# Moving work across three stage boundaries: the projection's last stores go into attention, biases and x are loaded by DMA in the setup, and attention's last values are closed first

**Profile.** How to read it: one execution, slowest core, us unless ns; L and a number is a source line. 1 busy time by engine, 2 the same in 40 slices (tenths; PEclk the granted TensorE clock), 3 DMA queues, 4 the chain that set the end, 5 groups by cost and what they waited for, 6 DMA issues and landing times. The chain is left out here.

```text
span 1979.2 us, 34096 instructions
## 1 busy us (share of the span) xinstructions
PE 1812.9 (92%) x12221; PEld 1300.6 (66%) x12221; DVE 1281.3 (65%) x3962; ACT 1002.7 (51%) x1810; POOL 868.8 (44%) x1329
## 2 busy tenths in 40 slices
PE   5999999977999999999999858899999999999995
PEld 3677777752444444444444448798988888988985
DVE  4566666647888888888888779455555545555553
ACT  1555555532667666666666543444444545444430
POOL 3455555553444444444444232344444444444521
PEclk9999999987999999999999869899999999999997
DMA  2266666674445454454554221233333333232366
GB/s 71 94 216 218 218 216 218 214 255 142 138 133 149 138 151 140 136 150 137 149 140 130 97 96 22 64 65 65 68 69 67 75 64 86 43 86 45 49 168 218
DMA packets 181696, 247.41 MB, mean 125 GB/s; under 512 B 29197, under 2 KB 144406, under 8 KB 175383
## 3 DMA queue, kind: packets, MB, share of 16 engines
q1 hardware_dynamic: 155604, 210.74, 34.7%
q0 software_dynamic: 24576, 33.57, 10.3%
q10 hardware_dynamic: 1348, 0.93, 0.2%
HBM read 127.20 MB, written 117.44 MB: 124 GB/s over the span
## 5 line engine op out<-in xcount | busy, mean ns | idle before, releaser
L1188 DVE CUSTOM_DVE_ANT_0 sums_seen<-s_ps,future 128x512 bf16<-128x512 f32 (+3 forms) x1024 | 451.8, 486 | 100.5 <-PE s_ps L946 93.7
L1147 ACT ACTIVATE prob<-s_ps 128x512 f32<-128x512 f32 x640 | 367.3, 604 | 238.5 <-PE s_ps L962 236.4
L1355 POOL TENSOR_SCALAR_AFFINE_SELECT prob<-prob 128x256 f32<-128x256 f32 (+1 forms) x640 | 231.1, 363 | 355.6 <-ACT prob L1147 351.5
L1511 POOL DMA_INDIRECT acc<-out,rows x128 | 202.1, 1579 | 414.2 <-DVE out L1757 404.2
L1573 PE MATMUL out_ps<-w_part,h_part 128*128 128x256 f32 x3072 | 366.3, 280 | 10.9 <-DVE out_part L1754 10.4
L1555 PE MATMUL h_ps<-exT_part,w_part 128*128 128x512 f32 x1536 | 365.0, 397 | 11.2 <-issue 5.9
L1573 PEld LDWEIGHTS out_ps<-w_part,h_part 128*128 128x128 f32 x3072 | 358.9, 190 | 12.5 <-DVE out_part L1754 11.8
L1555 PEld LDWEIGHTS h_ps<-exT_part,w_part 128*128 128x128 f32 x1536 | 290.3, 191 | 74.8 <-DVE exT_part L1705 6.2
L1630 ACT ACTIVATE h_raw<-h_ps,b 128x512 f32<-128x512 f32 x256 | 176.6, 690 | 321.3 <-issue 221.4
L1729 DVE TENSOR_TENSOR h_part<-h_raw,h_part 128x512 fp32r<-128x512 f32 x256 | 176.5, 693 | 183.8 <-ACT h_part L1630 183.4
L946 PE MATMUL s_ps<-k_stack,q_stack 96*128 96x512 bf16 (+3 forms) x1024 | 252.5, 308 | 22.4 <-PEq L298 10.0
(11 more groups left out here) (206 smaller groups left out, 2363.8 us busy)
## 6 DMA issues: line engine op xcount, KB each, us to landing
qk_dram<-qk_parts SPq DMA_DIRECT2D x64, 384.0 KB, 3.4
q_stack<-qk_dram SPq DMA_DIRECT2D x32, 768.0 KB, 6.3
k_stack<-qk_dram SPq DMA_DIRECT2D x32, 768.0 KB, 8.7
qk_dram<-qk_parts SPq DMA_DIRECT2D x64, 256.0 KB, 3.4
v_dram<-v_out SPq DMA_DIRECT2D x16, 1024.0 KB, 5.9
v<-v_dram SPq DMA_DIRECT2D x16, 1024.0 KB, 5.7
w_raw<-in_W SPq DMA_DIRECT2D x16, 1024.0 KB, 5.9
x_in<-in_x SPq DMA_DIRECT2D x16, 512.0 KB, 6.7
```

The lines of the kernel that those rows point to most:

```text
L1147: nc.scalar.activation(prob[:, j % SLOTS, f, :], s2_ps[:, (j * FILLS + f) % 2, :], ACT.Exp, scale=DK ** -0.5).then_inc(s.e_done, 1)
L1188: last = nc.vector.tensor_tensor_reduce(spare[2 * bank + n][:, 0:size], s1_ps[:, bank, col:col + size], keep.future[:, N - size:N], 1.0, M ...
L1355: nc.gpsimd.affine_select(out=block, in_=block, compare_op=ALU.is_ge, fill=0.0, base=0, pattern=[[0, len(cols)], [1, P]][2 - len(block.sha ...
L1511: pool.indirect_dma_start(out=keep.acc[:, :], out_offset=bass.IndirectOffsetOnAxis(ap=rows[slot][:, G * g + i:G * g + i + 1], axis=0), in_ ...
```

**Old kernel.**

- median of 3 runs: 1982.86 us
- profiled execution, its own time: 1981.02 us
- span of its trace: 1979.2 us
- TensorE matmul busy: 1812.9 us (92%)
- VectorE busy: 1281.3 us (65%)
- ScalarE busy: 1002.7 us (51%)
- GpSimd busy: 868.8 us (44%)
- setup ends, `project` begins: 28.25 us
- `project`'s last vector work begins; `attend` begins: 446.90 us; 456.83 us
- granted TensorE clock, 425 to 447, 457 to 480, 480 to 500 us: 0.77, 0.55, 1.00
- GpSimd's two operations to cut one tile of queries or keys (128x512): 0.61 and 1.16 us
- `run_experts` begins: 1156.10 us

**Computes.**

```python
# x: (16, 256, 16, 32); per image N = 512 tokens of C = 256 channels
theta, phi, g = theta_w @ x + theta_b, phi_w @ x + phi_b, g_w @ x + g_b     # 64 channels each
y = softmax(theta.T @ phi) @ g.T
x = batchnorm(w_w @ y + w_b) + x
t = tokens(x)                                          # (16, 512, 256)
q, k, v = split(layernorm(t) @ w_qkv + b_qkv)          # 16 heads of 16
t = t + softmax(causal(q @ k.T / 4)) @ v @ w_out + b_out
n = layernorm(t)
G, I = top_k(softmax(n @ Wg.T) over tokens, 128)       # per image and expert
t = t + scatter_add(I, G * (gelu(n[I] @ W1[e] + b1[e]) @ W2[e] + b2[e]))
```

**Patch.** In the setup the output bias and the experts' second bias are no longer spread over the partitions by products with a row of ones and copies, but by DMAs that read one row for all partitions; so is the bias of g. The first three images of x are loaded from the setup, behind its weights. `project` no longer waits for its stores: GpSimd's cuts of the last image's four tiles and SyncE's twelve stores of them are done at the start of `attend`, two tiles before the maxima of each of the first two quads. Buffers are laid out anew so that what is still being read isn't overwritten, and waits on the stores are set where `attend` first writes or reads such memory. In `attend`'s `end()` the last quad's values are closed ahead of the previous image's normalised tokens, and that image's gates come after the last output projection.

```diff
 def prepare_weights(nc, sems, keep, first, w):
...
-            (bout_row, w.b_out.rearrange("(a n) -> a n", a=1)),
-            (gb_row, w.g_b.rearrange("(a n) -> a n", a=1)),
-            (b2_row, w.b2.rearrange("(a e) n -> a (e n)", a=1)),
+            (gb_bc[:, :], w.g_b.rearrange("(a n) -> a n", a=1).broadcast_to([P, CI])),
...
                 for dst, src in loads[0::2]:
                     sp.dma_start(dst, src).then_inc(s_ld, 16)
+            for b in range(len(keep.xs)):
+                sp.dma_start(keep.xs[b][:, :, :], w.x.rearrange("b (k p) h w -> b p k (h w)", p=P)[b])\
+                    .then_inc(keep.x_loaded[b], 16)
+            sp.dma_start(keep.bout_bc[:, :], w.b_out.rearrange("(a n) -> a n", a=1).broadcast_to([P, C]))\
+                .then_inc(keep.biases_loaded, 16)
+            sp.dma_start(keep.b2_bc[:, :, :].rearrange("p e n -> p (e n)"),
+                         w.b2.rearrange("(a e) n -> a (e n)", a=1).broadcast_to([P, E * C]))\
+                .then_inc(keep.biases_loaded, 16)
...
-            pe.matmul(ps[:, 3, 0:C], ones[:, :], bout_row, start=True, stop=True)
-            pe.matmul(ps[:, 3, C:C + CI], ones[:, :], gb_row, start=True, stop=True).then_inc(s_pe, 1)
-            for j in range(4):
-                pe.matmul(ps[:, 4 + j, :], ones[:, :], b2_row[:, j * 512:(j + 1) * 512], start=True, stop=True)
...
-            nc.vector.tensor_copy(keep.bout_bc[:, :], ps[:, 3, 0:C])
-            link(nc.vector.tensor_copy(gb_bc[:, :], ps[:, 3, C:C + CI]))
...
-            nc.vector.tensor_copy(keep.b2_bc[:, :, :].rearrange("p e n -> p (e n)"),
-                                  ps[:, 4:8, :].rearrange("p j n -> p (j n)"))
...
 def project(nc, sems, keep, first, x):
...
+        def store_part(sp, b, i):
+            sp.wait_ge(s.parts_ready, 4 * b + i + 1)
+            for n, (t, end) in enumerate(QK_RUNS):
+                if i < 2:
+                    src = parts[:, i, 0:end - t, :]
+                else:
+                    src = parts[:, i, n:n + 1, :].broadcast_to([P, end - t, N])
+                sp.dma_start(parts_v[b, i % 2, i // 2][:, t:end, :], src).then_inc(parts_stored[i], 16)
...
-                for i in range(4):
-                    sp.wait_ge(s.parts_ready, 4 * b + i + 1)
...
+                if b < B - 1:
+                    for i in range(4):
+                        store_part(sp, b, i)
...
-            for b in range(XS + 1):
-                load(b, b % XS)
+            load(XS, 0)
...
-
-            sp.wait_ge(s.acc_stored, 16 * B)
-            sp.wait_ge(s.v_stored, 16 * B)
-            for i in range(4):
-                sp.wait_ge(parts_stored[i], STORED * B)
+            sp.wait_ge(keep.biases_loaded, 32)
...
-            for i in range(4):
-                cut_parts(B - 1, i)
...
+    return named(cut=lambda pool, i: cut_parts(pool, B - 1, i), store=lambda sp, i: store_part(sp, B - 1, i))
...
 def attend(nc, sems, keep, first, w, last_parts):
...
             load_v(0, 0)
-            load_max(0, 0, 0)
-            load_max(0, 0, 1)
+            for quad in range(2):
+                for i in (2 * quad, 2 * quad + 1):
+                    last_parts.store(sp, i)
+                load_max(0, 0, quad)
             images(step, end)(sp)
...
                 for kb in range(NB):
                     values(B - 1, 1, B // 2, QUADS - 1, kb)
-                    if kb == 1:
-                        turn_normed(B - 2, 0)
                 turn_values(B - 1, QUADS - 1)
-                turn_normed(B - 2, 1)
+                turn_normed(B - 2, 0)
                 for k in range(KC):
                     turn_attended(B - 1, 1, k)
-                gates(B - 2)
+                turn_normed(B - 2, 1)
                 for t in range(NB):
                     project_back(B - 1, t)
+                gates(B - 2)
                 turn_gates(B - 2)
...
                 normalise(B - 1, 1, QUADS - 2)
-                pick(9)
+                for r in (9, 10):
+                    pick(r)
                 normalise(B - 1, 1, QUADS - 1)
-                for r in (10, 11):
-                    pick(r)
+                pick(11)
...
             for quad in range(2):
+                for i in (2 * quad, 2 * quad + 1):
+                    last_parts.cut(pool, i)
                 split_max(0, quad)
```

More of the change, by code:

```diff
@@ L127, in prepare_weights @@
         qkv_raw = m.sb("qkv_raw", [P, KC, 3 * C])
-        rows = m.sb("bias_rows", [1, 3 * C + C + CI + E * C])
+        rows = m.sb("bias_rows", [1, 3 * C])
         qk_rows = m.sb("qk_rows", [1, 3, C])
@@ L134, in prepare_weights @@
         ps = m.psum("setup_psum", [P, 8, 512])
-        qkv_row, bout_row = rows[:, 0:3 * C], rows[:, 3 * C:4 * C]
-        gb_row, b2_row = rows[:, 4 * C:4 * C + CI], rows[:, 4 * C + CI:]
+        qkv_row = rows[:, :]
         block = ctx.enter_context(nc.Block())
@@ L206, in _ @@
                 pe.transpose(ps[:, 1, k * E:(k + 1) * E], wg_raw[:, k * P:(k + 1) * P], keep.ident[0:E, 0:E])
-            pe.transpose(ps[:, 2, 0:E * FB], b1_raw[:, :], keep.ident[0:E * FB, 0:E * FB])
-            pe.matmul(ps[:, 3, 0:C], ones[:, :], bout_row, start=True, stop=True)
-            pe.matmul(ps[:, 3, C:C + CI], ones[:, :], gb_row, start=True, stop=True).then_inc(s_pe, 1)
-            for j in range(4):
-                pe.matmul(ps[:, 4 + j, :], ones[:, :], b2_row[:, j * 512:(j + 1) * 512], start=True, stop=True)
+            pe.transpose(ps[:, 2, 0:E * FB], b1_raw[:, :], keep.ident[0:E * FB, 0:E * FB]).then_inc(s_pe, 1)
             pe.wait_ge(s_v, 2)
@@ L259, in _ @@
             nc.vector.tensor_copy(keep.wgT[:, :, 0:E], ps[:, 1, 0:KC * E].rearrange("p (k e) -> p k e", e=E))
-            nc.vector.tensor_copy(keep.b1T[:, :], ps[:, 2, 0:E * FB])
-            nc.vector.tensor_copy(keep.bout_bc[:, :], ps[:, 3, 0:C])
-            link(nc.vector.tensor_copy(gb_bc[:, :], ps[:, 3, C:C + CI]))
+            link(nc.vector.tensor_copy(keep.b1T[:, :], ps[:, 2, 0:E * FB]))
             dve.wait_ge(s_const, 3)
@@ L290, in project @@
     STORED = 16 * len(QK_RUNS)
-    x_loaded = [sems.sem(f"x_loaded{i}") for i in range(XS)]
+    x_loaded = keep.x_loaded
     names = ("thetaphi_done thetaphi_high thetaphi_read g_done g_ready s_done nmax_ready exp_done pt_done "
@@ L294, in project @@
              "mv_step mv_ready rstd_step rstd_ready x1b_ready u_ready uT_done uT_ready qk_done qk_high qk_read v_done "
-             "v_ready acc_stored v_stored parts_step parts_ready")
+             "v_ready parts_step parts_ready")
     s = named(**{n: sems.sem(n) for n in names.split()})
-    parts_stored = [sems.sem(f"parts_stored{i}") for i in range(4)]
+    parts_stored = keep.parts_stored
     with ExitStack() as ctx:
         m = Memory(nc, ctx)
-        xs = [m.sb(f"x_in{i}", [P, KC, N]) for i in range(XS)]
+        xs, x1b, parts, rest = keep.xs, keep.x1b, keep.parts, keep.rest
         xsh = m.sb("x_shifted", [P, KC, N])
@@ L313, in project @@
         x1 = m.sb("x1", [P, NB, C])
-        x1b = m.sb("x1b", [P, NB, C])
         stats = m.sb("ln1_stats", [P, NB, 6])
@@ L321, in project @@
         uT = [m.sb(f"ln1_uT{i}", [P, KC, N], F32R) for i in range(2)]
-        parts = m.sb("qk_parts", [P, 4, 3, N], BF16)
-        rest = m.sb("qk_rest", [P, 4, N])
         v = keep.v_out
@@ L343, in steps, with cut_parts @@
             return all_of
+        def store_part(sp, b, i):
[6 more added lines that the diff above has]
+                sp.dma_start(parts_v[b, i % 2, i // 2][:, t:end, :], src).then_inc(parts_stored[i], 16)
+        def cut_parts(pool, b, i):
+            wait_apart(pool, s.qk_read, 4 * b + i + 1, keep.passed)
+            nc.gpsimd.tensor_copy(parts[:, i, 1, :], rest[:, i, :]).then_inc(s.parts_step, 1)
+            wait_apart(pool, s.parts_step, 4 * b + i + 1, keep.passed)
+            nc.gpsimd.tensor_tensor(parts[:, i, 2, :], rest[:, i, :], parts[:, i, 1, :], ALU.subtract)\
+                .then_inc(s.parts_ready, 1)
         @block.sync
@@ L354, in store @@
                 sp.wait_ge(s.x1b_ready, b + 1)
-                sp.dma_start(acc_v[b], x1b[:, :, :]).then_inc(s.acc_stored, 16)
-                for i in range(4):
-                    sp.wait_ge(s.parts_ready, 4 * b + i + 1)
[L358 to L363, removed]
+                sp.dma_start(acc_v[b], x1b[:, :, :]).then_inc(keep.acc_stored, 16)
+                if b < B - 1:
+                    for i in range(4):
+                        store_part(sp, b, i)
                 sp.wait_ge(s.v_ready, 2 * b + 2)
-                sp.dma_start(v_v[b], v[:, :, :, :].rearrange("p t h d -> p t (h d)")).then_inc(s.v_stored, 16)
-            for b in range(XS + 1):
-                load(b, b % XS)
+                sp.dma_start(v_v[b], v[:, :, :, :].rearrange("p t h d -> p t (h d)")).then_inc(keep.v_stored, 16)
+            load(XS, 0)
             store(0)
@@ L639, in values @@
                 if i == 0 and past(b, 1):
-                    dve.wait_ge(s.v_stored, 16 * b)
```

(58 more changed lines are left out.)

**Forecast.** The prediction took a single chain through setup, projection, attention and experts to set the time. Its terms summed as 1982.9 - 8 - 0.5 - 2.4 = 1972 us, expected between 1966 and 1977.5 us.

**Effect.** The edit saved 0.55% of the run time.

The changed kernel takes 1973.22 us (median of 5 runs, 1971.03 to 1976.44), the kernel before 1983.54 us on the same chip (5 runs, 1982.07 to 1986.69). The ratio is 0.9945 with a 95% interval of 0.9930 to 0.9961: about 10 us or 0.55% faster. The profiled execution took 1971.03 us.

A forecast was written before the change was run, and what follows sets the result against it.

The forecast's parts named there:

- the setup: Before the projection: without the bias products TensorE begins near 23.6 us instead of 31.74 us, 8 us won.
- the overlap: Projection to attention: attention starts 8.6 us earlier, but SyncE's queue hands back nearly all; about 0.5 us is left.
- the last chain: Attention's end: closing the last values first makes the last projection 3.6 us earlier, VectorE waits 1.2 us; 2.4 us won.
- What is won before either stage should last to the end: Projection and attention: TensorE is over 90% busy inside them, so time won before either should last to the end.
- The strongest way to no gain: Images 0 and 1: stores delay them, TensorE's clock stays low, image loads delay the weights; 1984 us; within 0.3% chance 0.11.

**Why the prediction was right, and which of its terms were off.**

The prediction was 1972 us, between 1966 and 1977.5 us, from three terms: 8 us for the setup, 0.5 us for the overlap of projection and attention, 2.4 us for the last chain. Measured were 1973.22 us against 1983.54 us, ratio 0.9945 (0.9930 to 0.9961).

**The main cause of the gain is the setup.** With the changed setup alone the kernel took 1978.38 us against 1984.95 us, ratio 0.9961 (0.9947 to 0.9975). The prediction said that without the bias products (7.14 us on TensorE) the setup would end near 23.2 us, held by GpSimd's 6.92 us memset, and that x, already loaded, would let TensorE begin near 23.6 us instead of 31.74 us. The trace of the changed kernel has the memset's end at 23.13 us, the last vector copy's at 23.29 us, and TensorE's first product at 23.60 us: 8.14 us ahead, as said. The setup's own end gave 4.69 us of that, and x being there already 3.45 us. The loads of x and of the spread biases did not hold up the weights to speak of: these were there at 12.31 to 12.87 us in seven traces, before at 12.40 us.

**That this lead lasts to the end was said too strongly.** "What is won before either stage should last to the end" held for steady work: a middle stretch of the projection took 317.07 us in the changed kernel and 317.10 us before, and 593.55 us of attention were the same to 0.01 us. But near 40 us TensorE's granted clock fell to half for some microseconds in six of seven traces with the changed setup, and the lead shrank to 5.3 to 7.9 us there (7.45 us in the seventh, without such a dip). Part of the loss is no dip: from image 0's copy of its attended values to image 1's it took 22.24 to 22.86 us in these seven traces and 21.89 us before, also in the trace without one (22.25 us), where VectorE's wait for the first product of image 0's residual was 4.44 us instead of 4.02 us; why is open. This is the term that was sized by the best case: in the trace with the setup alone it delivered 5.3 us at the end of the projection, in the changed kernel's own trace 7.76 us.

**The overlap was worth almost nothing, for the reason given but not by the sum given.** Attention started 8.32 us further ahead (predicted 8.6 us), and 7.22 us of it were gone by image 1. The prediction said that the first rows would land 5 us later after attention's start, the second ones and the issue of the next image's stacks 10 us later, because SyncE first issues the stores and GpSimd first fills and cuts; it charged 5, then 2.5, then 2 to 3 us for that and kept 0.5 us of the 8.6. But these charges add up to 9.5 to 10.5 us, more than 8.6, so the 0.5 us don't follow from them; that they lie near the 1.1 us measured is luck. Measured were 5.4, 7.0 and 7.1 us: the last of the first rows landed 19.97 us after attention's start instead of 14.55, the last of the second ones after 29.20 us instead of 22.20, and the stacks were issued after 28.19 us instead of 21.11. The first delay cost less than its size, as TensorE had come to these rows only 2.35 us after they had landed: the first exponentials came 3.10 us later.

Another 3.53 us were lost by the maxima of image 0's last quad (TensorE waits 1.59 us for the second rows, and the clock then fell to half again for 3.4 us), and 0.59 us at the stack, together 7.2 us. With the stores put back, the stretch from the projection's last vector work to image 1 took 56.32 and 58.72 us in two kernels, and 56.91 us before, against 55.29 to 55.87 us in four traces with the overlap; the 58.72 us hold a stretch of half clock that the other trace of the same start, and the kernel before, don't have.

That SyncE's queue is the larger part of it is shown by an edit, though by one trace: with the same twelve stores issued by ScalarE, idle at that time, the stretch took 51.17 us and the kernel 1969.35 us against 1984.95 us, ratio 0.9922 (0.9905 to 0.9940). TensorE's waits for the second rows and for the stack were gone, and with them the second stretch of half clock, which all four traces with the stores on SyncE have; how much of the 4.64 us each is worth was not taken apart. The queue is not all of it. The first scores started no earlier, 21.03 us after attention's start against 20.02 us, although SyncE issued the first of their rows 1.6 us sooner and the last 0.8 us sooner; the last one took 4.47 us to land instead of 2.70 us, among the stores' transfers.
The Trainium skill, "DMA: Bandwidth & Descriptors", section "Issuing engines are not separate DMA queues", says that starting transfers from several engines saves only the sequencer's time, "which is usually small relative to the DMA itself". The first rows agree with it: two queues brought them no sooner. Over the whole stretch the saving was not small here: a dozen issues ahead of small loads that TensorE waits for were worth 4.64 us, and the measurement decides.

**The last chain was worth more than forecast.** The prediction took TensorE's 4.71 us of idleness in front of the normalised tokens, said that the last output projection would start 3.6 us earlier, and took off 1.2 us for VectorE's wait on the gates, which now come behind it. Measured were 4.28 us and a wait of 0.60 us; the chain from the copy of the last but one quad's values to the experts took 32.08 us instead of 35.27 us, 3.19 us less. The mechanism was right; the gain was sized too low and the cost of the gates too high, while the output projection itself took 0.39 us longer (4.11 us instead of 3.72 us), which was not counted. Nor was the clock: with the old order it was at half for 10.2 us of this chain in three traces of three, with the new one for 3.4 us in five of five; how much of the 4.28 us is that, and not the order itself, was not taken apart. Putting only the old order back gave 35.09 us there and 1976.71 us against 1984.95 us, ratio 0.9957 (0.9940 to 0.9973).

**The total was closer than its terms, by luck.** In the changed kernel's trace the terms are 8.14, 1.10 and 3.19 us, together 12.4 us where 10.9 us were forecast; 0.38 us in the projection, 1.19 us in attention's last image and 0.76 us in the experts took the surplus, so that the span fell by 10.1 us. None of these three was forecast.

The strongest way to no gain, that the stores and loads would delay images 0 and 1 by far more than the early start wins, did not come about. Its premise did in part: the clock was full for the first 2 us of attention, at half from there to 26 us after its start and again from 29 to 33 us, where in the kernel before it was at half for the first 21 us and full behind them.

**What to carry to other kernels.**

Taking a barrier's wait away moves the start of the next stage, not its pace: before counting the gain, list what the queue that issued the waited-for transfers has to do next, and move the deferred ones to a queue whose engine is idle there. At a stage boundary, ask which engine is the last at the barrier once the obvious item is gone; here it was a memset on GpSimd, and 0.2 us behind it the vector chain ended. In a drain at the end of a stage, let the chain that feeds the next stage go first, and put the work of the image before into its gaps.

**What the runs showed that was not expected.**

Beside the one behind the second rows, two short stretches of half clock come and go between executions of kernels with the same work there. One lies near 40 us, in the first images of the projection. In the changed kernel's trace:

```profile
37.00:40.00 3.00, 0.79 (x5) 0.36 (x4) 1.75 (x3) 2.77 (x8) 0.00 (x0) 1.00 0.00 0
40.00:43.00 3.00, 3.00 (x16) 2.92 (x15) 0.49 (x1) 1.17 (x2) 0.00 (x0) 0.51 0.00 0
43.00:46.00 3.00, 2.13 (x10) 0.57 (x8) 0.98 (x3) 0.00 (x0) 0.00 (x0) 0.92 0.02 5
```

TensorE was idle for 2.2 us of the three before the clock fell, waiting for exponentials. From the projection's first product to image 1 it took 44.56 us before and 45.07 us in the one changed trace without a dip, 44.83 us with this short one, and 46.48 to 47.22 us in the five where the clock stayed at half for longer. The 44.83 us are two things that cancel: in that trace the projection's first products came 0.85 us apart for only 2.7 us and 0.43 us apart from then on (before, only after 5.3 us; the clock's row reads 1.00 there in both), which put it 1.46 us ahead of the kernel before, and the dip took 1.37 us of that back.

The other lies in attention's last image: the same stretch of it took 23.47 to 23.48 us in three traces (before, setup alone, stores from ScalarE) and 24.54 to 24.71 us in five, where the clock was at half for 3.4 us within it (0.76 to 0.82 in two stretches of 4 us). Which traces have it goes with none of the parts of the change.

The levels seen are 0.50 and 1.00 of full speed, 1.2 and 2.4 GHz; by "TensorE: Matmul & The Clock Gate" in the Trainium skill, section "What's actually happening", these are the gate's only two levels, and values between them in a row are a mix over its stretch.

The experts' stage, where nothing was changed, took from 823.1 to 828.0 us in the eight traces. What places a dip isn't settled: filling the idle time in the setup did not prevent the first one. Together the two dips move the time by up to 4 us and the experts' stage by up to 5 us, so the terms of a change of this size can be read from the order of time, but not from three or five times alone.
